# Full-width loop passes, paced late weights, a ring of sixteen gathered tiles, and route sums on TensorE in an attention and mixture-of-experts kernel

## The diff under test

The up passes of a pair are regrouped: the 64 remaining gate columns and the 64 remaining up columns of an expert stand together in the weights and make one pass of 128 columns, so that all passes are full width. The remaining down passes read 128 rows, of which the half that belongs to the other expert is zero in the activations. ScalarE takes the gates in two instructions and VectorE the products in three. Weights of experts 24 to 30 are loaded one after each gate pass of the first seven pairs. The ring of gathered tiles grows from 8 to 16, using the room of the transposed residual, and gathers are issued eight pairs ahead. At the end of the loop the first spill up is put ahead of the last down, and the passes of spill pairs are interleaved. At the end TensorE sums the routes of every second token tile, with diagonal weight matrices that ScalarE makes, after 36 passes whose results are unused. Smaller edits move two variances from ScalarE to VectorE and shift three one-hot rows.

```diff
-RING = 8
-LEAD = 4
+RING = 16
+LEAD = 8
+SPILL_LEAD = 4
-CHUNKS = ((0, 1), (1, 2), (2, 4), (4, 6), (6, 7), (7, 8))
+ON_PE = (1, 3, 5, 7)
+PIECES = ((0, 0, 2), (0, 2, 4), (1, 0, 4), (2, 0, 4), (3, 0, 4), (4, 0, 4), (5, 0, 4), (6, 0, 4), (7, 0, 2), (7, 2, 4))
+ADD_ORDER = (0, 2, 1, 4, 3, 6, 5, 7)
+IDLE_END = 36
-ROWS_ON_ACT = (13, 14, 15, 26, 27, 28, 29, 30, 31)
+ROWS_ON_ACT = (13, 14, 15, 29, 30, 31)
-EARLY_DOWNS = 5
+EARLY_DOWNS = 4
+UP0 = I0 + 2 * I1
...
+        def weight_matrix(k, c):
+            at = ON_PE.index(k) * TOPK + c
+            return xnT.rearrange("p c t -> p (c t)")[:, at * P:(at + 1) * P]
+        def sum_bank(k):
+            return (ps_h[0], ps_h[1], ps_g[1], ps_g[0])[ON_PE.index(k)]
         def spill_slot(s):
-            return (s + 1) % SLOTS
+            return (s + 2) % SLOTS
...
-            sp.wait_ge(z_ready, NT)
-            for e in range(NEXT, LAST):
+            for e in range(LATE, LAST):
+                sp.wait_ge(m_gate, e - LATE + 1)
                 load_late(e)
-            sp.wait_ge(idx_done, 1)
-            for e in range(LATE, NEXT):
-                load_late(e)
...
-            for n, (a, b) in enumerate(CHUNKS):
-                sp.dma_start(landing[:, a:b, :, :], yv[:, a:b, :, :]).then_inc(y_in[n], 16)
+            for n, (k, c, d) in enumerate(PIECES):
+                sp.dma_start(landing[:, k, c:d, :], yv[:, k, c:d, :]).then_inc(y_in[n], 16)
...
             for m in range(PAIRS):
-                if m == PAIRS - LEAD:
+                if m + LEAD < PAIRS:
+                    gathers(m + LEAD)
+                if m == PAIRS - SPILL_LEAD:
                     pool.wait_ge(spill_idx_ready, 1)
-                if m + LEAD < PAIRS + OFTEN:
-                    gathers(m + LEAD)
+                if PAIRS <= m + SPILL_LEAD < PAIRS + OFTEN:
+                    gathers(m + SPILL_LEAD)
                 scatters(m)
...
-                a.activation(gate[:, :], ps_g[m % 2][:, 0:2 * I], ACT.Silu).then_inc(m_silu, 1)
+                a.activation(gate[:, 0:BOTH], ps_g[m % 2][:, 0:BOTH], ACT.Silu)
+                a.activation(gate[I1:2 * I1, BOTH:2 * BOTH], ps_g[m % 2][0:I1, BOTH:2 * BOTH], ACT.Silu).then_inc(m_silu, 1)
...
+            act.wait_ge(w4_ready, 1)
+            for k in ON_PE:
+                for c in range(TOPK):
+                    last = a.activation(weight_matrix(k, c), ident[:, :], ACT.Copy, scale=w4[:, k, c:c + 1])
+                last.then_inc(scales_ready, 1)
...
-                for bank, at, done in ((ps_g[n], 0, m_gate), (ps_h[n], I, m_up)):
+                for bank, to_col, at, done in ((ps_g[n], 0, 0, None), (ps_g[n], BOTH, I0, m_gate), (ps_h[n], 0, UP0, m_up)):
                     for i in range(2):
                         for c in range(HC):
-                            t.matmul(bank[:, i * P:(i + 1) * P], w_up(2 * m + i, c)[:, at:at + I0], xgT[:, i, c, :],
-                                     start=(c == 0), stop=(c == HC - 1))
-                    for c in range(HC):
-                        for i in range(2):
-                            last = t.matmul(bank[i * I1:(i + 1) * I1, BOTH:BOTH + P], w_up(2 * m + i, c)[:, at + I0:at + I],
-                                            xgT[:, i, c, :], start=(c == 0), stop=(c == HC - 1), tile_position=(0, i * I1))
-                    last.then_inc(done, 1)
+                            last = t.matmul(bank[:, to_col + i * P:to_col + (i + 1) * P], w_up(2 * m + i, c)[:, at:at + P], xgT[:, i, c, :],
+                                            start=(c == 0), stop=(c == HC - 1))
+                    if done is not None:
+                        last.then_inc(done, 1)
...
                 for n in range(2):
-                    t.matmul(ps_y[n][:, 0:H], made[n * I1:(n + 1) * I1, BOTH:BOTH + P], w_down1(2 * m + n), start=False, stop=True).then_inc(r_dn, 1)
+                    t.matmul(ps_y[n][:, 0:H], made[:, BOTH + n * P:BOTH + (n + 1) * P], wdb[:, m, :], start=False, stop=True).then_inc(r_dn, 1)
...
-            down(PAIRS - 1)
             pe.wait_ge(spill_ready, 1)
             n_pairs = t.value_load(spills[0:1, 0:1], min_val=0, max_val=SPILL_PAIRS)
+            with pe.If(n_pairs > 0):
+                spill_up(0)
+            down(PAIRS - 1)
+            for q in range(OFTEN):
+                with pe.If(n_pairs > q):
+                    spill_up(2 * q + 1)
+                    spill_first(q)
+                    if q + 1 < OFTEN:
+                        rows_T(NE + 2 * q + 2)
+                        rows_T(NE + 2 * q + 3)
+                if q + 1 < OFTEN:
+                    with pe.If(n_pairs > q + 1):
+                        spill_up(2 * q + 2)
+                with pe.If(n_pairs > q):
+                    spill_second(q)
+                    spill_down(q)
...
+            for _ in range(IDLE_END):
+                t.matmul(ps_g[0][:, :], ones[:, :], wide[:, :], start=True, stop=True)
+            for k in ON_PE:
+                pe.wait_ge(scales_ready, ON_PE.index(k) + 1)
+                for n, (tile, c, d) in enumerate(PIECES):
+                    if tile == k:
+                        pe.wait_ge(y_in[n], 16)
+                        for a in range(c, d):
+                            last = t.matmul(sum_bank(k)[:, 0:H], weight_matrix(k, a), landing[:, k, a, :], start=(a == 0), stop=(a == TOPK - 1))
+                last.then_inc(y_summed, 1)
...
-                v.tensor_tensor(act_T[m % 2], ps_h[m % 2][:, 0:2 * I], gate[:, :], ALU.mult).then_inc(m_act, 1)
+                made, rests = act_T[m % 2], ps_g[m % 2]
+                v.tensor_tensor(made[:, 0:BOTH], ps_h[m % 2][:, 0:BOTH], gate[:, 0:BOTH], ALU.mult)
+                for i in range(2):
+                    cols = slice(BOTH + i * P, BOTH + (i + 1) * P)
+                    last = v.tensor_tensor(made[i * I1:(i + 1) * I1, cols], rests[I1:2 * I1, cols], gate[I1:2 * I1, cols], ALU.mult)
+                last.then_inc(m_act, 1)
...
+            def add_sum(k):
+                dve.wait_ge(y_summed, ON_PE.index(k) + 1)
+                v.tensor_tensor(xres[:, k, :], sum_bank(k)[:, 0:H], xres[:, k, :], ALU.add).then_inc(final, 1)
+
+            for k in ADD_ORDER:
+                if k in ON_PE:
+                    add_sum(k)
+                else:
+                    add_routes(k)
```

More of the change, by code:

```diff
@@ L112, in build @@
         ctx_sum = scratch(D + 1, B)
+        sim_mv = scratch(P, 4).rearrange("p (k s) -> p k s", k=2)
         scratch = space(wgu, LATE * W, NEXT * W)
@@ L158, in build @@
         z2 = xn
-        spill_eqr3 = xnT.rearrange("p c t -> p (c t)").bitcast(BF16).rearrange("p (n r) -> p n r", n=NC)
-        eqr3 = [eqr_first[:, n, :] if n < NC // 2 else spill_eqr3[:, n, :] for n in range(NC)]
+        xnT_flat = xnT.rearrange("p c t -> p (c t)")
+        eqr_second = xnT_flat.bitcast(BF16).rearrange("p (n r) -> p n r", n=NC)
+        eqr3 = [eqr_first[:, n, :] if n < NC // 2 else eqr_second[:, n, :] for n in range(NC)]
+        spill_eqr3 = wgu[:, 4 * W:4 * W + NC * P // 2].bitcast(BF16).rearrange("p (n r) -> p n r", n=NC)
         rt_b = sb("rt_b", [P, NE])
@@ L195, in build @@
         token_weight = weight_i[:, :].bitcast(F32)
-        xg = [xn[:, u, :] for u in range(RING)]
+        xg = [xn[:, u, :] for u in range(NT)] + [xnT_flat[:, u * H:(u + 1) * H] for u in range(RING - NT)]
         xgT = sb("xgT", [P, 2, HC, P])
-        gate = sb("gate", [P, 2 * I])
-        sg = gate.rearrange("p (n i) -> p n i", n=2)
-        h = sb("h", [P, 2 * I])
+        gate = sb("gate", [P, 4 * P])
+        sg = gate[:, 0:2 * I].rearrange("p (n i) -> p n i", n=2)
+        h = sb("h", [P, 4 * P])
         hT = sb("hT", [P, 4 * P])
         y = sb("y", [P, 4, H])
-        act_T = [h[:, 0:2 * I], hT[:, 0:2 * I]]
+        act_T = [h, hT]
         landing = wgu[:, 0:NC * H].rearrange("p (k c h) -> p k c h", k=NT, c=TOPK)
@@ L244, in build @@
         scattered = [sem(f"scattered{n}") for n in range(4)]
-        y_in, final, out_done = [sem(f"y_in{n}") for n in range(len(CHUNKS))], sem("final"), sem("out_done")
+        w4_ready, scales_ready, y_summed = sem("w4_ready"), sem("scales_ready"), sem("y_summed")
+        y_in, final, out_done = [sem(f"y_in{n}") for n in range(len(PIECES))], sem("final"), sem("out_done")
         def w_up(e, c):
@@ L358, in load_spill @@
                 if s < SLOTS:
-                    sp.wait_ge(r_dn, min(PARTS * (s + 2), 2 * SLOTS * 2))
-                    if s == SLOTS - 1:
+                    sp.wait_ge(r_dn, min(PARTS * (s + 3), 2 * SLOTS * 2))
+                    if s >= 2:
                         sp.wait_ge(spill_idx_done, 1)
@@ L397, in _ @@
             for q in range(4):
-                sp.wait_ge(final, 2 * q + 2)
+                sp.wait_ge(final, max(ADD_ORDER.index(2 * q), ADD_ORDER.index(2 * q + 1)) + 1)
                 sp.dma_start(ov[:, 2 * q:2 * q + 2, :], xres[:, 2 * q:2 * q + 2, :]).then_inc(out_done, 16)
@@ L570, in _ @@
             exponential(0)
-            square(4)
             exponential(1)
```

(94 more changed lines are left out.)

## The computation

```python
# x: (4, 256, 256); W_k and the rest as inputs
kv = ctx @ W_k.T + b_k
out = einsum('bij,bjd->bid', layernorm(x), kv)
sim = einsum('bid,bjd->bij', out, kv) * 256 ** -0.5
sim = (sim - mean(sim)) * rsqrt(var(sim) + 1e-6) * ln_gamma + ln_beta
x = x + softmax(sim)
xf = layernorm(x)                                    # 1024 tokens, H = 256
top_vals, top_idx = top_k(xf @ router_w.T + router_b, 4)   # of E = 32
combine = softmax(top_vals) * 1.8                    # spread over the experts
g = silu(einsum('th,eih->tei', xf, gate_w))          # I = 192
u = einsum('th,eih->tei', xf, up_w)
routed = einsum('tei,ehi,te->th', g * u, down_w, combine)
shared = (silu(xf @ shared_gate_w.T) * (xf @ shared_up_w.T)) @ shared_down_w.T
return x + routed + shared
```

## The kernel as it stood

| quantity | value |
|---|---|
| time, median of 3 | 214.75 us (214.41 to 218.52) |
| profiled execution, time and span | 215.64 us, 213.8 us |
| PE busy | 162.5 us (76%), 1166 instructions |
| PEld busy | 106.5 us (50%) |
| DVE busy | 95.2 us (45%) |
| ACT busy | 58.9 us (28%) |
| POOL busy | 76.8 us (36%) |
| chain, share by engine | PE 55%, DVE 12%, ACT 9%, another core or an unknown queue 9%, DMA 6%, issue 6% |

### Its profile

The page is one execution under the profiler, slowest core; times in us unless marked ns, Lnnn a source line. Parts: engine busy times, 40 slices in busy tenths (PEclk is TensorE's granted clock), DMA queues, the critical chain, the costliest instruction groups (busy, mean ns, idle before and its releaser), DMA issues.

```text
span 213.8 us, 3503 instructions
## 1 busy us (share of the span) xinstructions
PE 162.5 (76%) x1166; PEld 106.5 (50%) x1168; DVE 95.2 (45%) x325; ACT 58.9 (28%) x190; POOL 76.8 (36%) x92
## 2 busy tenths in 40 slices
PE   4999998999918899969969968789699987720000
PEld 1454344565506777748747756567487742200000
DVE  3495788796610154725453332022212131221994
ACT  2045887977301222210212011022112013220000
POOL 4041000000376025775554744654565552330000
PEclk9999999999985999996988999979969999995555
DMA  3899999599999932236979827889831311117962
GB/s 110 238 389 367 376 364 348 196 311 349 376 308 335 333 97 81 77 100 171 295 217 297 276 87 230 289 270 281 285 94 63 98 49 52 49 55 247 403 250 85
DMA packets 20537, 47.54 MB, mean 222 GB/s; under 512 B 3298, under 2 KB 11874, under 8 KB 19490
## 3 DMA queue, kind: packets, MB, share of 16 engines
q1 hardware_dynamic: 17058, 37.82, 54.0%
q0 software_dynamic: 3456, 9.44, 13.1%
HBM read 40.44 MB, written 6.82 MB: 221 GB/s over the span
## 4 chain that ended last, share of the span: by engine, by line
PE 55%; DVE 12%; ACT 9%; another core or an unknown queue 9%; DMA 6%; issue 6%; POOL 1%; POOLq 0%; DVEq 0%; ACTq 0%
PE ps_g L896 8%; PE ps_h L896 7%; DVE xres L1420 7%; PE ps_x L882 5%; PE ps_g L900 5%; PE ps_y L930 4%; PE ps_g L916 4%; PE ps_h L900 3%; DMA xn<-rows_d,idx 3%; PE ps_y L932 3%; PE ps_x L746 3%; ACT xgT L636 2%; ACT xn L506 2%; DMA wgu<-y_d 2%
## 5 line engine op out<-in xcount | busy, mean ns | idle before, releaser
L438 POOL DMA_INDIRECT y_d<-y,to x36 | 36.2, 1006 | 53.2 <-DVE y L1356 47.1
L432 POOL DMA_INDIRECT xn<-rows_d,idx x36 | 35.0, 973 | 46.3 <-DVE idx L1260 35.6
L896 PE MATMUL ps_g<-xgT,wgu 128*128 128x128 f32 x128 | 20.7, 310 | 9.5 <-ACT xgT L636 6.3
L636 ACT ACTIVATE xgT<-ps_x 128x256 f32<-128x256 f32 x36 | 12.4, 383 | 48.8 <-PE ps_x L882 24.8
L896 PEld LDWEIGHTS ps_g<-xgT,wgu 128*128 128x128 f32 x128 | 17.4, 210 | 14.9 <-ACT xgT L636 8.3
L1356 DVE COPY y<-ps_y 128x256 f32<-128x256 f32 x36 | 13.7, 419 | 19.9 <-PE ps_y L932 13.2
L896 PE MATMUL ps_h<-xgT,wgu 128*128 128x128 f32 x128 | 21.7, 320 | 0.0
L642 ACT ACTIVATE gate<-ps_g 128x384 f32<-128x384 f32 x16 | 7.9, 491 | 47.0 <-PE ps_g L900 18.9
L1344 DVE TENSOR_TENSOR h<-ps_h,gate 128x384 f32<-128x384 f32 x8 | 4.5, 558 | 36.1 <-issue 21.1
L896 PEld LDWEIGHTS ps_h<-xgT,wgu 128*128 128x128 f32 x128 | 18.4, 222 | 3.5 <-issue 3.5
L1420 DVE SCALAR_TENSOR_TENSOR xres<-wgu,w,xres 128x256 f32<-128x256 f32 x32 | 13.9, 480 | 6.9 <-DMA wgu<-y_d 6.5
(11 more groups left out here) (217 smaller groups left out, 244.1 us busy)
## 6 DMA issues: line engine op xcount, KB each, us to landing
wgu<-in_w_gu SPq DMA_DIRECT2D x6, 1536.0 KB, 13.9
wgu<-in_w_gu SPq DMA_DIRECT2D x24, 384.0 KB, 11.2
wda<-in_w_da SPq DMA_DIRECT2D x25, 128.0 KB, 10.6
wda<-in_w_da SPq DMA_DIRECT2D x6, 512.0 KB, 14.3
wgu<-y_d SPq DMA_DIRECT2D x4, 512.0 KB, 7.4
wgu<-y_d SPq DMA_DIRECT2D x2, 1024.0 KB, 8.0
wdb<-in_w_db SPq DMA_DIRECT2D x25, 64.0 KB, 10.3
wdb<-in_w_db SPq DMA_DIRECT2D x12, 128.0 KB, 14.8
```

The costliest lines, as they stand in the source:

```text
L432: g.indirect_dma_start(xg[j % RING], None, rows_d, bass.IndirectOffsetOnAxis(ap=idx[:, j:j + 1], axis=0)).then_inc(gathered[j % RING], 16)
L438: g.indirect_dma_start(y_d, bass.IndirectOffsetOnAxis(ap=to[:, j:j + 1], axis=0), y[:, j % 4, :], None).then_inc(scattered[j % 4], 16)
L636: a.activation(xgT[:, j % 2, :, :], ps_x[j % 2][:, 0:HC * P].rearrange("p (c t) -> p c t", c=HC), ACT.Copy).then_inc(r_xTc, 1)
L896: t.matmul(bank[:, i * P:(i + 1) * P], w_up(2 * m + i, c)[:, at:at + I0], xgT[:, i, c, :], start=(c == 0), stop=(c == HC - 1))
```

## A guess before measuring

The prediction took TensorE's in-order passes and waits that let its clock fall as the bound, then a serial VectorE tail; 2 - 3.5 - 2 - 4.5 - 0.3 = -8.3 us gave 206.5 us, range 201 to 212 us.

## On the chip

Slower: a run takes 1.1% more time than it did.

The changed kernel took 217.85 us (median of 18 runs, 216.21 to 220.29) against 216.19 us for the kernel before on the same chips. The ratio is 1.0112, with a 95% interval of 1.0079 to 1.0145: slower by 1.1%, where 206.5 us was forecast. The profiled execution took 218.18 us, with a span of 216.4 us.

What follows compares the result with a forecast made beforehand.

Steps and rivals of the forecast that it cites:

- the ring of 16: Gathers in the loop: the deeper ring brings little by itself, as later row transposes do not wait for gathers; no term.
- the passes: Pairs in the loop: full-width and zero-padded down passes cost about 0.14 us more a pair, 2 us over sixteen.
- the sum: Whole kernel: 2 - 3.5 - 2 - 4.5 - 0.3 = -8.3 us, giving 206.5 us.
- the tail: End of the kernel: VectorE's additions fall from 32 to twenty, 14.37 to 9.0 us; 4.5 us saved if TensorE's clock holds.
- The rival: Loop: paced weights bring two more 4.28 us waits, about 12 us, ending slower near 218.5 us; chance of slower 0.06.
- The waits in the loop: Loop: waits such as the 4.28 us one recur on the chain; nothing clearly removes them, so they were left.
- The first gather: Start of the loop: holding back late weights saves 3.5 us, an estimate of half of 6.92 us.
- The spill stage: After the loop: reordering fills about one 1.48 us wait for VectorE, with smaller ones 2 us saved in all.

## Looking back

### Why the prediction was wrong

**The main cause.** The prediction said that the ring of 16 brings little by itself, since later transposes do not wait for gathers, and put no term for it into the sum. That is the step that failed. A deeper lead is also a longer unbroken run of transfers issued by GpSimd: 18 gathers over 22.4 us instead of ten over 12.4 us. From about 68 us on, 12 us into the run of the changed kernel, TensorE's semaphore updates reach ScalarE and VectorE late, up to 12.67 us after the pass by the profile, and TensorE idles 13.13 us behind the first pair. The release follows GpSimd's run and not the passes: in the three kernels that were measured with 18 gathers in a row and different passes or weight loads, the last late update comes 3.2 to 3.5 us after the run's end, though the pass that it belongs to ends 10.1 to 12.7 us before it. With the lead alone put back to four pairs the changed kernel took 211.03 us, 0.981 of the kernel before (0.9739 to 0.9882) instead of 1.0112 (1.0079 to 1.0145). With ring and lead alone put into the kernel before, that took 1.0303 of its time (1.0206 to 1.0399), with a wait of 10.98 us at the same place. With eight of the first 16 tiles of the changed kernel brought by plain transfers of fixed rows, issued by SyncE during the same passes, it took 0.9573, and the wait was 2.40 us. The net loss, 3%, is less than 13 us: with gathers eight pairs ahead none are left to issue in the middle of the loop, and TensorE had no wait from 137 to 163 us. Over the loop it idled 27.20 us with a lead of eight and 16.89 us with four. The 211.03 us with four lie inside the forecast range of 201 to 212 us, but that is luck: as told below, the passes gained where the sum had a loss, and the tail gained nothing.

**The rival named the right outcome for a wrong reason.** The prediction had the kernel ending slower, near 218.5 us, if the paced weights brought more waits; 217.85 us is close to that by luck. With the weights loaded where they were before, and all else as changed, the kernel took 1.0063 (1.0008 to 1.0118), an interval that overlaps the changed kernel's. The pacing is not the cause.

**The passes.** The sum put 24 full-width passes at the duration of the old ones, 1.09 us for eight, and so made a pair 0.14 us longer, 2 us in all. In the changed kernel eight such passes take 0.89 us, the four transposing ones 0.44 instead of 0.59 us, and a pair 4.83 us instead of 5.44 us. With the full-width passes alone in the kernel before, TensorE's work over the loop fell from 96.98 to 85.99 us: 11.0 us less where 2 us more was forecast. The old durations held the price of going from full to half-width tiles and back, which the prediction took for the price of the pass. The Trainium skill, "TensorEngine Tiling (Array Packing)", section "Key Properties", says that a change of the tiling mode drains TensorE. The trace agrees with 0.20 us more for eight full-width passes that stand between half-width ones.

**The waits in the loop.** The prediction saw waits of some 4 us on the chain, found nothing in the change that removes them, and left them as they were. They are not fixed: they come with the same late signals, and a faster pair meets more of them. The wait of 4.28 us that the prediction quoted, at 134.90 us of the kernel before, is one: updates for passes that end from 135.78 us on are recorded from 139.09 to 139.30 us, after GpSimd has issued four transfers up to 137.78 us. A pair needs two gathers and two scatters, four issues of about 1.3 us or 5.2 us on GpSimd, so that with a pair of 4.83 us GpSimd has no pause left. With the full-width passes alone GpSimd issued 16 transfers without a break up to 105.76 us, six updates for passes from 98.12 us on were recorded from 107.38 us, and TensorE waited 7.62 us there. Idle time of the loop rose from 11.77 to 18.28 us, and of 11.0 us only about 1% of the whole time, 2.2 us, reached the end (0.9899, 0.9834 to 0.9963).

**The first gather.** Half of 6.92 us was to be saved by pacing the weights; the first gather took 6.38 us, 0.54 us less. In both kernels the DMA engines were full from 56 to 62 us (share 1.02 before, 0.98 after) and in the changed kernel this is for the most part weights that the change does not pace, issued before 49 us. Beside the changed kernel with unpaced weights the pacing brings the first up pass 2.0 us nearer to the first gather's issue (8.40 instead of 10.45 us), but what ends the wait behind that pair is GpSimd's run, so these 2 us do not reach the end.

**The spill stage and the tail.** From the start of the last pair's down passes or the first spill up, whichever came first, to the end of the last copy of results, it is 172.94 to 189.22 us before and 175.84 to 191.48 us after: 16.3 against 15.6 us, 0.6 us less where 2 us less was forecast. From there to the end of the span it is 24.6 us before and 24.9 us after, where 4.5 us less was forecast. The prediction took VectorE's 14.37 us of additions for the limit, and made it a condition that TensorE's clock holds. It held: behind the 36 unused passes the granted clock was 1.00 from 199 us on, where the kernel before had 0.50. But with 20 additions left instead of 32, VectorE waited 11.7 us for the routes' reads (6.5 us before), and its additions still spanned 14.1 us, 199.74 to 213.83 us. The reads ran at 297 to 413 GB/s from 199 to 211 us and were started 4.0 us later, at 197.04 instead of 193.03 us: 2.3 us of that from the stages before, the rest because the last scatter took longer to land (4.33 instead of 2.58 us). Whether a smaller number of pieces would read faster was not tried.

**What stays open.** The runs show that a long run of GpSimd's indirect transfers is what delays TensorE's signals; they do not show where the updates are held, nor why they were on time for the first 12 us of the run. Five updates for passes that end between 96.97 and 99.13 us by the profile are recorded between 101.60 and 101.80 us, which looks like a queue that is let go at once; that the passes themselves ended later than the profile models is not excluded. Nor are the issuing on GpSimd, the indirect addressing and the landing of these transfers told apart.

### What to carry to other kernels

A prefetch that GpSimd issues has a price while it is issued: before the lead is deepened, look at what the other engines do during the run of issues. In the runs here TensorE waited 0.6 to 2.4 us behind the first pair with ten gathers in a row and 10.9 to 13.1 us with 18; filling a deep ring in shorter runs was not tried. Where an engine starts long after the profile says that its input was ready, compare the semaphore's own update with the end of the producing instruction, and see which engine was busy issuing at that time. A duration that is read from a row holds the neighbours' price too: passes that change the array's layout between groups are costed from a row that does not.

### What was unexpected of the hardware

Late in a run of 18 indirect transfers issued by GpSimd every 1.25 us, and for 3.15 us after it, TensorE's semaphore updates came 8.85 and 12.67 us after its passes; from 85 to 89.5 us, when GpSimd issued none, they came within 0.02 us. With eight transfers of the same size issued by SyncE in 3.65 us in place of eight of the 18, the updates at this place were at most 2.11 us late. Eight full-width float32 passes took 1.09 us between half-width groups and 0.89 us among their own kind, at a granted clock of 1.0 in both.
